# Decay factors of the GpSimd steps in two PSUM banks, 20 such steps instead of 16, diagonal fills on two banks

**Profile.** How to read it: one execution, slowest core, us unless ns; L and a number is a source line. 1 busy time by engine, 2 the same in 40 slices (tenths; PEclk the granted TensorE clock), 3 DMA queues, 4 the chain that set the end, 5 groups by cost and what they waited for, 6 DMA issues and landing times. The chain is left out here.

```text
span 269.4 us, 4522 instructions; the slowest of 8 cores (266.2 to 269.4 us)
## 1 busy us (share of the span) xinstructions
PE 229.2 (85%) x1560; PEld 177.4 (66%) x1560; DVE 239.4 (89%) x367; ACT 193.2 (72%) x311; POOL 178.3 (66%) x189
## 2 busy tenths in 40 slices
PE   5789379887897749969989798998899998899995
PEld 5538366666797749858869697886754444555574
DVE  3579999999999997999999999999999799879441
ACT  1249149889796649999898896997905899895310
POOL 4214989998669990099998999899466994031100
PEclk9999779999999986999999999999999999999999
DMA  6899300000000002999700000000000000000201
GB/s 166 251 328 281 122 1 1 7 0 0 4 1 0 2 0 96 257 302 309 287 1 2 1 0 2 0 2 1 2 1 0 0 2 1 0 0 0 80 13 67
DMA packets 4672, 17.47 MB, mean 65 GB/s; under 512 B 1237, under 2 KB 1493, under 8 KB 2986
## 3 DMA queue, kind: packets, MB, share of 16 engines
q1 hardware_dynamic: 4650, 17.18, 20.7%
HBM read 16.09 MB, written 1.09 MB: 64 GB/s over the span
## 5 line engine op out<-in xcount | busy, mean ns | idle before, releaser
L519 POOL TENSOR_TENSOR pp<-hh,cb 128x512 f32<-128x512 f32 (+1 forms) x62 | 73.5, 1214 | 21.3 <-DVE hh L1229 20.0
L628 ACT ACTIVATE w<-dsum,neg_a 128x512 f32<-128x512 f32 x64 | 42.2, 713 | 16.8 <-DVE w L1203 13.1
L883 PE MATMUL y<-ident,pp 128*128 128x128 f32 x256 | 42.0, 282 | 10.4 <-POOL pp L519 6.6
L628 ACT ACTIVATE w<-delta,neg_a 128x512 f32<-128x512 f32 x64 | 45.1, 715 | 7.4 <-DVE hh L1229 7.2
L856 PE MATMUL dbu<-dg,dut 128*128 128x128 f32 x256 | 37.1, 297 | 10.6 <-DVE w L1203 8.6
L1229 DVE TENSOR_TENSOR_SCAN hh<-w,hst,aux 128x512 f32<-128x512 f32 (+1 forms) x40 | 42.8, 1100 | 0.8 <-POOL pp L519 0.5
L856 PEld LDWEIGHTS dbu<-dg,dut 128*128 128x128 f32 x256 | 34.0, 209 | 14.2 <-issue 7.6
L883 PEld LDWEIGHTS y<-ident,pp 128*128 128x128 f32 x256 | 27.9, 141 | 20.2 <-POOL pp L519 17.6
L1229 DVE TENSOR_TENSOR_SCAN hh<-w,hst,dbu 128x512 f32<-128x512 f32 (+1 forms) x32 | 36.8, 1190 | 0.2 <-PE dbu L864 0.2
L856 PE MATMUL aux<-dg,dut 128*128 128x128 f32 x256 | 34.0, 282 | 2.1 <-DVE w L1203 1.3
L856 PEld LDWEIGHTS aux<-dg,dut 128*128 128x128 f32 x256 | 31.9, 198 | 3.6 <-issue 3.4
(11 more groups left out here) (176 smaller groups left out, 411.7 us busy)
## 6 DMA issues: line engine op xcount, KB each, us to landing
cb<-in_w_pieces SPq DMA_DIRECT2D x4, 1024.0 KB, 10.3
cb<-c_dram SPq DMA_DIRECT2D x4, 1024.0 KB, 11.6
xl<-in_x_lead SPq DMA_DIRECT2D x4, 256.0 KB, 3.8
xo<-in_x_own SPq DMA_DIRECT2D x2, 512.0 KB, 9.7
hh<-b_dram SPq DMA_DIRECT2D x1, 1024.0 KB, 8.5
work_lead<-in_w_pieces SPq DMA_DIRECT2D x1, 1024.0 KB, 13.5
dsum<-in_w_pieces SPq DMA_DIRECT2D x1, 1024.0 KB, 16.5
xl<-in_w_pieces SPq DMA_DIRECT2D x1, 1024.0 KB, 19.2
```

Source lines behind the costliest of these rows:

```text
L519: nc.gpsimd.tensor_tensor(pp[:, r % 4, lo:hi], hh[:, r % 4, lo:hi], cb[:, n // per, n % per * CH + lo:n % per * CH + hi], ALU.mult).then_i ...
L628: nc.scalar.activation(da[:, g % DA], source, ACT.Exp, scale=neg_a[:, a, n:n + 1]).then_inc(exp_ready, 1)
L883: i = nc.tensor.matmul(y[:, t, a * P:(a + 1) * P], pp[:, r % 4, t * P:(t + 1) * P], ident[:, :], is_transpose=True, start=False, stop=(s = ...
```

**Old kernel.**

| what | value |
|---|---|
| median of 3 runs | 271.06 us |
| span of the profiled execution, slowest core | 269.4 us (cores 266.2 to 269.4) |
| VectorE busy | 239.4 us, 89% |
| TensorE matmul busy | 229.2 us, 85% |
| ScalarE busy | 193.2 us, 72% |
| GpSimd busy | 178.3 us, 66% |
| the 64 leading steps on VectorE | from 41.66 us to 112.4 us of the span |

**Reference program.**

```python
deltaA = jnp.exp(delta[..., None] * A)                  # decay of (position, channel, state)
deltaB_u = delta[..., None] * Bm[:, :, None, :] * u[..., None]
def step(h, inp):
    dA, dBu, c = inp
    h = dA * h + dBu
    y = jnp.einsum('bdn,bn->bd', h, c)
    return (h, y)
x = x + scan(layernorm(x)) ; x = x + ffn(layernorm(x))  # ffn: two ternary-weight matmuls, exact gelu between
```

**Patch.** The decay factor of a GpSimd step goes to one of two PSUM banks (`aux`) instead of a slot of `da` in SBUF, and VectorE writes its product over `pp`. GpSimd takes 20 steps (five states) instead of 16. The diagonal fills of the leading steps, 44 instead of 48, use the two other banks (`dbu`) alone. The broadcast B lies in `bs` instead of `hh`, and ScalarE waits for the last GpSimd product before it writes `bs`.

```diff
@@ -54,12 +54,12 @@
-    N_DIRECT = 4
+    N_DIRECT = 5
     DIRECT = list(range(NS - N_DIRECT, NS))
     LEAD_DIAG = list(range(NS - N_DIRECT))
     BY_PE = [(n, a) for n in LEAD_DIAG for a in range(ND)]
     BY_POOL = [(n, a) for n in DIRECT for a in range(ND)]
-    POOL_STEPS = [4, 5, 6, 7, 8, 10, 11, 12, 16, 17, 18, 22, 25, 33, 42, 47]
+    POOL_STEPS = [4, 5, 6, 8, 9, 11, 12, 14, 16, 18, 20, 22, 25, 28, 32, 36, 40, 44, 48, 52]
     lead_steps = []
     made = [0, 0]
     for i in range(STEPS):
@@ -177,12 +177,13 @@
         raw = [cb[:, k, :] for k in range(CG)]
         raw += [work_lead[:, :], dsum[:, :, :].rearrange("p a t -> p (a t)")[:, 0:F], work[OWN], spare[:, :]]
-        b_wide = hh
+        b_wide = bs[:, :, :].rearrange("p r t -> p (r t)")[:, 0:N_DIRECT * CH].rearrange("p (n t) -> p n t", n=N_DIRECT)
         y = ps("y", [P, NT, 512])
         dbu = ps("dbu", [P, 2, 512])
         aux = ps("aux", [P, 2, 512])
         fill = [dbu[:, 0], dbu[:, 1], aux[:, 0], aux[:, 1]]
+        direct_da = [aux[:, 0], aux[:, 1]]
         xl_in = [sem(f"xl_in{t}") for t in range(NT)]
         xo_in = [sem(f"xo_in{p}") for p in range(PAIRS)]
@@ -244,20 +245,25 @@
         step_of_fill = [i for i, (_, pool_turn, _) in enumerate(lead_steps) if not pool_turn] + [STEPS + r for r in range(RUNS)]
+        step_of_direct = [i for i, (_, pool_turn, _) in enumerate(lead_steps) if pool_turn]
         fill_of_own = [len(BY_PE) + r for r in range(RUNS)]
         def bank_of(f):
+            if f < len(BY_PE):
+                return f % 2
             return FILLS - 2 + f % 2 if f >= fill_of_own[SECOND] else f % FILLS
-        def before_fill(f):
-            return f - (2 if f >= fill_of_own[SECOND] else FILLS)
+        def step_before_fill(f):
+            users = [step_of_fill[e] for e in range(f) if bank_of(e) == bank_of(f)]
+            if f >= len(BY_PE):
+                users += [i for k, i in enumerate(step_of_direct) if 2 + k % 2 == bank_of(f)]
+            return max(users, default=None)
         last_fill_of_diag = [j * ND + ND - 1 for j in range(len(LEAD_DIAG))] + [fill_of_own[n * ND + ND - 1] for n in OWN_DIAG]
-        step_of_direct = [i for i, (_, pool_turn, _) in enumerate(lead_steps) if pool_turn]
         ABS_BY_ACT = [k for k in range(CG) if k not in ABS_BY_DVE]
         SIGN_BY_ACT = [k for k in range(WP) if k not in SIGN_BY_DVE]
         tern_of = [(tern_dve, SIGN_BY_DVE.index(k) + 1) if k in SIGN_BY_DVE else (tern_act, SIGN_BY_ACT.index(k) + 1)
@@ -387,7 +393,7 @@
                 sp.dma_start(b_dram, dc[ONE - N_DIRECT:ONE, :]).then_inc(b_stored, 16)
                 sp.dma_start(raw[2], w_pieces[2]).then_inc(raw_in[2], 16)
                 sp.wait_ge(b_stored, 16)
-                sp.dma_start(b_wide[:, :, :].rearrange("p n t -> p (n t)"),
+                sp.dma_start(bs[:, :, :].rearrange("p r t -> p (r t)")[:, 0:N_DIRECT * CH],
                              b_dram.rearrange("n t -> (n t)").partition_broadcast(P)).then_inc(b_wide_in, 16)
                 for k in range(3, CG):
                     sp.dma_start(raw[k], w_pieces[k]).then_inc(raw_in[k], 16)
@@ -622,10 +628,18 @@
                         nc.scalar.activation(dut[:, c, 2 * g:2 * g + 2], y[:, 2 * g:2 * g + 2], ACT.Copy).then_inc(dut_ready, 1)
                 def decay(g, a, n, source):
                     if g >= DA:
-                        act.wait_ge(step_done, g - DA + 1)
+                        act.wait_ge(step_done, step_of_fill[g - DA] + 1)
                     nc.scalar.activation(da[:, g % DA], source, ACT.Exp, scale=neg_a[:, a, n:n + 1]).then_inc(exp_ready, 1)
+                def direct_decay(k, a, n, source):
+                    if k >= 2:
+                        act.wait_ge(step_done, step_of_direct[k - 2] + 1)
+                    else:
+                        act.wait_ge(z_ready, ND)
+                    nc.scalar.activation(direct_da[k % 2], source, ACT.Exp, scale=neg_a[:, a, n:n + 1]).then_inc(exp_ready, 1)
                 def scale_b(m, t):
@@ -683,15 +697,20 @@
                             evac_dut(OWN, p)
                     if i < ND:
                         act.wait_ge(dsum_ready, a + 1)
-                    decay(i, a, n, dsum[:, a, 0:CH])
+                    if pool_turn:
+                        direct_decay(k, a, n, dsum[:, a, 0:CH])
+                    else:
+                        decay(k, a, n, dsum[:, a, 0:CH])
+                act.wait_ge(direct_done, len(BY_POOL))
                 for t in range(NT):
                     scale_b(0, t)
                 for s in range(STEPS):
                     n, a = divmod(s, ND)
                     if s < ND:
                         act.wait_ge(delta_ready, ND + a // 2 + 1)
-                    decay(STEPS + s, a, n, delta[:, OWN, a])
+                    decay(len(BY_PE) + s, a, n, delta[:, OWN, a])
                     if n + 1 in OWN_SCALED:
                         scale_b(OWN_SCALED.index(n + 1), a)
@@ -841,11 +860,11 @@
                     i.then_inc(dut_full, 1)
                 def free_fill(f):
-                    if f < FILLS:
+                    if f < 2:
                         pe.wait_ge(z_ready, f + 1)
                     else:
-                        pe.wait_ge(step_done, step_of_fill[before_fill(f)] + 1)
+                        pe.wait_ge(step_done, step_before_fill(f) + 1)
                 def by_diagonal(c, f, j, a):
                     pe.wait_ge(dg_ready, j + 1)
@@ -1200,8 +1219,12 @@
                     else:
                         dve.wait_ge(fill_done, k + 1)
-                    nc.vector.scalar_tensor_tensor(da[:, i % DA], da[:, i % DA], 1.0, pp[:, k % 4] if pool_turn else fill[bank_of(k)],
-                                                   ALU.mult, ALU.mult, accum_out=hst[:, s:s + 1]).then_inc(step_done, 1)
+                    if pool_turn:
+                        nc.vector.scalar_tensor_tensor(pp[:, k % 4], direct_da[k % 2], 1.0, pp[:, k % 4],
+                                                       ALU.mult, ALU.mult, accum_out=hst[:, s:s + 1]).then_inc(step_done, 1)
+                    else:
+                        nc.vector.scalar_tensor_tensor(da[:, k % DA], da[:, k % DA], 1.0, fill[bank_of(k)],
+                                                       ALU.mult, ALU.mult, accum_out=hst[:, s:s + 1]).then_inc(step_done, 1)
                 def product(r):
                     s, lo, hi = runs[r]
@@ -1226,7 +1249,7 @@
                         dve.wait_ge(carried, r - 4 - (SECOND - SPLIT) + 1)
                     if r >= SECOND:
                         dve.wait_ge(carried, r - SECOND + 1)
-                    nc.vector.tensor_tensor_scan(hh[:, r % 4, lo:hi], da[:, (STEPS + s) % DA, lo:hi],
+                    nc.vector.tensor_tensor_scan(hh[:, r % 4, lo:hi], da[:, (len(BY_PE) + s) % DA, lo:hi],
                                                  fill[bank_of(fill_of_own[r])][:, lo:hi], hst[:, s:s + 1],
                                                  ALU.mult, ALU.add).then_inc(step_done, 1)
                     if r - 1 in PROD_BY_DVE:
```

**Predicted.** VectorE was taken to pace the leading stage, with TensorE and GpSimd soon the limits. 271.1 - 5.3 (collected gain) + 1 (fewer fill banks) = 266.8, rounded down for cheaper GpSimd products to 266.4 us, between 263 and 270 us.

**Outcome.** The kernel now needs 2.7% more time.

The changed kernel takes 278.64 us (median of 4 runs, 277.02 to 285.06) against 271.06 us before: 1.0274 times as long, 95% interval 1.0217 to 1.0331. It is slower, where a small gain was forecast. The profiled execution has a span of 275.9 us (269.4 before). The highest time of each comes from an execution in which half of the chip ran slowed; the ratio leaves it out, and without it the medians are 277.64 and 271.05 us.

The account below looks back on a forecast made before the run.

Parts of the forecast that it names:

- VectorE sets the pace of the stage before: Leading stage: VectorE is busy through all of 52 to 80 us, while TensorE and GpSimd have some free time.
- A step with its decay in PSUM takes 0.68 instead of 1.34 us: VectorE's GpSimd steps: 678 ns with one PSUM operand instead of 1344 ns; 16 times 0.67, 10.7 us off VectorE.
- TensorE's free time in 28 us of the stage: Leading stage: TensorE's 5.3 us free; about that much, half of the 10.7 us, expected to be collected.
- Two banks for the fills instead of four cost about 1 us, in the last eleven steps: Leading stage's end: TensorE only two fills ahead, nine instead of eight fills after the pause; about 1 us lost.
- ScalarE, with two banks for the decays of the GpSimd steps, may run only two of them ahead, which should rarely bind: Decays of the GpSimd steps: ScalarE may run only two such steps ahead, rarely binding; no size given.
- Four more GpSimd steps cost VectorE nothing: Leading stage: four extra GpSimd steps cost VectorE nothing more and take four fills, 4.6 us, from TensorE.
- The named way to the other side: Leading stage: VectorE instructions of 1 to 6 us drain two banks, fills set the pace; 274 us; any slowdown over 2%: 0.06.
- The clock: Fills after the pause at 100 us: two took 3.75 us instead of 2.3.
- GpSimd's own product shortened too: GpSimd products: cheaper once VectorE leaves the SBUF pair of reads; forecast rounded down a little, to 266.4 us.

**Why the prediction was wrong.**

The forecast was 266.4 us, between 263 and 270 us; the changed kernel took 278.64 us.

The main cause is the loss of two of the four PSUM banks for the diagonal fills (TensorE's products that VectorE's steps consume). The kernel before, with that one edit, takes 287.93 us, 17.0 us more than the 270.90 us of the kernel before in the same series. The rest of the change gives back less than that: decays in PSUM instead of SBUF bring two banks with 16 GpSimd steps from 287.93 to 280.53 us (-7.4), and 20 instead of 16 such steps bring it to 278.64 us (-1.9). The sum, 17.0 - 7.4 - 1.9 = 7.7, closes by construction, since each term is the step from one kernel to the next; as ratios to the kernel before, the chain is 1.0626, 1.0355 and 1.0274. Each of the three ratios has an interval of about 1 to 1.5 us to either side, so the smallest term, 1.9 us, is the least certain.

The price of the banks depends on the order of the steps. With 20 GpSimd steps in the new order and decays in SBUF, the kernel took 275.20 us with four fill banks and 286.98 us with two, 11.8 us more. Told in this order, the steps cost 4.3 us, the banks 11.8 us, and the decays in PSUM give back 8.3 us. The banks are the largest term either way.

- **VectorE sets the pace of the stage before.** Right: it was busy for 69.0 of 71.0 us there. In the changed kernel it isn't alone any more: it is busy for 62.9 of 78.7 us, and in 13.6 us of the rest it waits in the loop of fill, step, freed bank, next fill.
- **A step with its decay in PSUM takes 0.68 instead of 1.34 us.** Right: 685 ns, and none of the 20 took over 693 ns, while with both operands in SBUF they had taken between 680 and 2632 ns. The Trainium skill (SBUF — State Buffer, Who interferes with whom) says that a VectorE instruction with two SBUF inputs contends with a GpSimd instruction that reads SBUF, and one with at most one doesn't, outside the faster modes that use both ports. The trace agrees for these steps: steps with a PSUM operand held at about 0.68 us while GpSimd made its products. The prediction priced the gain at 10.7 us and counted 5.3 us of it, TensorE's free time in 28 us of the stage; with two fill banks the runs show 7.4 us collected at 16 steps and 8.3 at 20, more than was counted. What it would be worth with four fill banks wasn't run.
- **Two banks for the fills instead of four cost about 1 us, in the last eleven steps.** This is the step that failed. It was sized by one fill more after one pause, as if the fills elsewhere in the stage kept pace. In this kernel TensorE can't use its free time when no bank is free to write to. Two banks alone cost 17.0 us (11.8 us in the new order), spread over the stage: VectorE waited for fills 14 times in that kernel, 11.6 us, and 16 times, 13.6 us, in the changed one. With a third bank for the fills, at the price of one decay bank, the waits fell to 6.7 us and the time to 272.73 us. The reason is in the order of work. VectorE uses a fill in about 0.61 us and TensorE makes one in about 1 us (two back to back took 1.95 us, and 3.75 us at the lower clock), so runs of diagonal steps live on fills made in advance, while VectorE does other work; two banks store two, four banks four. The 5.3 us that TensorE had free in 28 us were no measure of what VectorE could gain.
- **ScalarE, with two banks for the decays of the GpSimd steps, may run only two of them ahead, which should rarely bind.** Right as far as VectorE goes: 0.7 us of its waits in the changed kernel are for decays. ScalarE itself stood 8.1 us before the decays into PSUM, but the same two fill banks with decays in eight SBUF slots took 286.98 us, not less.
- **Four more GpSimd steps cost VectorE nothing.** Right with PSUM decays: VectorE was busy for 62.9 us with 20 such steps and 62.8 us with 16, and the kernel was 1.9 us faster. With SBUF decays and four banks the 20 steps cost 4.3 us.
- **The named way to the other side**, that each long VectorE instruction drains two banks and the fills then set the pace, was this mechanism, with 274 us; all ways to a slowdown of over 2% had a chance of 0.06. It was the right mechanism, given too small a chance and too small a price. After four scalings that held VectorE from 94.44 to 100.68 us, a GpSimd step and two diagonal steps ran and the third diagonal step waited 1.51 us; after the signs of a weight piece, two ran and the third waited 1.69 us. Before, four steps ran off stored fills at that place, from 99.37 to 101.80 us.
- **The clock.** The forecast had the lower clock only in the fills behind one pause (two in 3.75 us). TensorE's clock was granted at 0.87 of full speed in the mean of the stage, against 0.95 before (the levels are 1.2 and 2.4 GHz), and at 0.50 from 40 to 44 us, where TensorE had stood for 2.84 us and the next two fills took 3.75 us. It isn't the main cause: with 20 GpSimd steps, decays in SBUF and four fill banks one core had 0.90 in the stage, which took 75.0 us with VectorE idle for 1.9 us; with two fill banks as the only difference one core had 0.91, and the stage took 83.1 us with VectorE idle for 11.1 us. But the clock adds to the waits. In one and the same execution of the changed kernel, one core had the full clock from 50 to 100 us and another 0.93 (PE, PEld, DVE, ACT, POOL, then the clock):

```profile
50.00:100.00 50.00, 39.76 (x278) 33.26 (x278) 44.03 (x106) 42.22 (x65) 42.55 (x30) 1.00 0.01 2
50.00:100.00 50.00, 41.52 (x277) 35.99 (x275) 42.31 (x104) 41.13 (x63) 41.45 (x29) 0.93 0.01 2
```

  VectorE waited for fills 3.7 us there on the first and 6.2 us on the second, and their stages took 75.8 and 78.7 us; before the change the eight cores took 69.0 to 71.0 us. So on the slowest core about 3 us of the 7.7 us may be the clock's (an estimate, 78.7 less 75.8 us); the first core, with the full clock from 50 to 100 us, still lies 4.8 us above the slowest before. In the last pause, where it was tried, keeping TensorE busy with 36 transposes cut three fills from 4.54 to 3.21 us and left the time at 278.31 us.

How the 17.0 us of two banks divide in detail is only partly shown: in the stage VectorE's idle time rose by 12.9 us and its busy time by 2.8 us (the clamps of two weight pieces took 3.0 instead of 1.4 us, four scalings 7.1 instead of 6.0 us), and about 1.3 us lie outside these two profiles' stages.

**What to carry to other kernels.**

A PSUM bank between a slow producer and a fast consumer is storage, and its worth is read from the runs of consecutive consumer steps and from the consumer's other instructions between them, not from the producer's share of busy time: here 0.61 us per step against 1 us per fill, or 1.9 us at the lower clock, meant that the stored fills carried each run. Before banks are moved to another use, the cheap test is to run the old kernel with that many banks fewer. A shorter instruction on the bottleneck engine is only worth its price if what feeds it keeps up; here it returned 7.4 us with 16 steps and 8.3 us with 20, and the banks it was bought with cost 17.0 and 11.8 us.

**What the runs showed of the hardware that was not expected.**

- ScalarE's exponential of 128x512 values took 681 ns into PSUM and 712 ns into SBUF in the changed kernel, from the same source. The Trainium skill (PSUM — Partial Sum Buffer, Specifications (TRN2)) has ScalarE faster to PSUM than to SBUF; the trace agrees.
- GpSimd's own product shortened too, once VectorE read only one operand from SBUF: from 1522 ns in the mean of 16 to 1320 ns in the mean of 20, where 20 steps with decays in SBUF had 1624 ns. The forecast had this in kind, without a size.
- A VectorE instruction with a single SBUF operand can be held up as well: the 16-bit clamp of a weight piece took 0.69 us before and in one of two places after, but 2.35 us at 106.30 us, beside GpSimd's rounding of a piece (2.94 us from 105.17 us). Before, the rounding had ended at 101.29 us and the clamp started at 103.05 us. The rounding moved by 6.0 us, behind a diagonal for which GpSimd waited 4.05 us until TensorE had used the old one, and the clamp by only 3.3 us, so the two came to lie on each other.
